# Cross-attention and expert layer: scores ahead of the weighing, a scaling moved to ScalarE, GpSimd's list and the turn from attention to experts reordered

### What is the reference?

```python
# per sequence; H = 256, 16 heads of 16
q, k, v = layernorm(x) @ Wq.T + bq, ctx @ Wk.T + bk, ctx @ Wv.T + bv
probs = softmax(where(mask, clip(q k^T / 4), -50))
delta = rs * ((probs @ v) @ Wo.T + bo)
x = x + (delta - mean(delta)) / sqrt(var(delta) + eps) * gamma + beta
h2 = layernorm(x)
combine = top-2 of softmax(h2 @ gate_w.T), renormalised
expert = sum_e (gelu(h2 @ wd[e].T + bd[e]) * combine[e]) @ wu[e].T + combine @ bu
x = x + expert + gelu(h2 @ ws_d.T + bs_d) @ ws_u.T + bs_u
```

### What was edited?

In each chunk the scores of the third and fourth sequences come ahead of the weighing of the first and second, with explicit waits for the banks and buffers that they share. The scaling and centring of a delta go from VectorE to ScalarE (`scale_delta`, two activations for a chunk), and VectorE is left with a product by gamma and a sum, each over the whole chunk. ScalarE copies the values in four instructions for a chunk where there were eight. GpSimd's list of a chunk is put in another order, it makes one more coefficient for a delta, and its share of the expert rests goes to VectorE. In the last chunk both transposes of group 0 come together, the delta of chunk 4 is added there, and in group 0 the work of the three engines is put in another order. Six products of a zeroed buffer run on TensorE before the first keys (`WARM = 6`, a constant that was there and unused). The hunks that declare or drop buffers and semaphores are left out below.

```diff
...
@@ -37,7 +36,7 @@
 XB_OF = {c: n for n, cs in enumerate(XB) for c in cs}
-DELTA_IN = {3: 0, 4: 1, 5: 2, 6: 3}
+DELTA_IN = {3: 0, 4: 1, 5: 2, 6: 3, 7: 4}
 C_BQ, C_BK, C_BV, C_BD, C_BS, C_RS = 0, KT, 2 * KT, 3 * KT, 3 * KT + PM, 3 * KT + PM + 1
...
@@ -344,15 +344,17 @@
-            def scores(b0, slot):
+            def scores(c, b0):
+                if b0:
+                    pe.wait_ge(e_ready, BPC * c + b0)
                 for b in (b0, b0 + 1):
...
                                           kt_sb[rows, hf, b, :, :].rearrange("p r s -> p (r s)"),
-                                          qbd[rows, slot, hf, :, b * S:(b + 1) * S])
+                                          qbd[rows, c % 2, hf, :, b * S:(b + 1) * S])
                 done.then_inc(s_psum, 1)
@@ -405,7 +407,7 @@
                     pe.wait_ge(k0_ready, 2)
-                scores(0, c % 2)
+                scores(c, 0)
                 if c == 0:
@@ -416,12 +418,11 @@
                     transpose_h2(0)
+                    transpose_h2(1)
+                scores(c, 2)
                 pe.wait_ge(vbd_ready, c + 1)
...
                 weigh(c, 1)
-                scores(2, c % 2)
-                if not nxt:
-                    transpose_h2(1)
                 if c:
@@ -529,8 +530,7 @@
                         add(o, gc_hi[:, m, tok], wup_lo[:, m, :])
-                pe.wait_ge(gc_lo_ready, (PM - 1) * (g + 1))
-                pe.wait_ge(gc_lo2_ready, g + 1)
+                pe.wait_ge(gc_lo_ready, PM * (g + 1))
                 for n, (o, tok) in enumerate(tiles):
@@ -546,8 +546,11 @@
                     transpose_h2(2 * g + 3)
-                combine_to_rows(g)
+                if g:
+                    combine_to_rows(g)
                 down(g, 2)
+                if g == 0:
+                    combine_to_rows(g)
                 if not nxt:
@@ -559,6 +562,9 @@
+            pe.wait_ge(warm_set, 1)
+            for n in range(WARM):
+                matmul(b_pv[:, 0:CH], dent[:, 0:P], dent[:, :])
             pe.wait_ge(wk_in, 16)
@@ -638,17 +644,19 @@
                 act.wait_ge(v_psum, c + 1)
+                to = vbd[:, c % 2].rearrange("p (g n) q r d -> p n r g q d", n=2)
+                src = b_q[:, :].rearrange("p (g r q d) -> p r g q d", g=2, r=2, d=HD)
                 for n in rows:
                     for par in range(2):
-                        for g in range(BPC // 2):
-                            src = b_q[S * n:S * n + S, g * H + par * P:g * H + par * P + P]
-                            done = nc.scalar.activation(vbd[S * par:S * par + S, c % 2, 2 * g + n, :, par, :],
-                                                        src.rearrange("p (q d) -> p q d", d=HD), ACT.Copy)
+                        done = nc.scalar.activation(to[S * par:S * par + S, n, par],
+                                                    src[S * n:S * n + S, par], ACT.Copy)
                 if rows[-1] == 1:
...
                 act.wait_ge(s_psum, BPC // 2 * c + b // 2 + 1)
+                if b > 1:
+                    act.wait_ge(p_ready, BPC * c + b - 1)
                 src = b_rows[:, :].rearrange("p (r b h q) -> p b r h q", r=2, b=2, h=KT)
@@ -659,6 +667,9 @@
                 exp(c, 1)
+                if not nxt:
+                    take_h2t(0)
+                    take_h2t(1)
                 if c:
@@ -668,8 +679,6 @@
                     take_q(c + 1, (c + 1) % 2)
-                else:
-                    take_h2t(0)
                 exp(c, 2)
@@ -682,11 +691,21 @@
                     normalise2(2)
-                    take_h2t(1)
+                    normalise2(3)
                     take_logits(0)
-                    normalise2(3)
+                    scale_delta(5)
+                if 1 < c < NCH - 1:
+                    scale_delta(c - 2)
                 if 0 < c < NCH - 2:
                     take_ht(c + 2)
+            def scale_delta(c):
+                act.wait_ge(coef_o, c + 1)
+                for t in range(TPC):
+                    n = c * TPC + t
+                    done = nc.scalar.activation(tile(y_sb, c, t), tile(y_sb, c, t), ACT.Identity,
+                                                bias=nmc_d[:, n:n + 1], scale=coef_d[:, n:n + 1])
+                done.then_inc(u_ready, 1)
@@ -732,8 +751,11 @@
                     take_h2t(2 * g + 3)
-                take_combine(g)
+                if g:
+                    take_combine(g)
                 gelu(g, 2)
+                if g == 0:
+                    take_combine(g)
                 if not nxt:
@@ -749,6 +771,9 @@
                         normalise2(c)
+                if g == 0:
+                    scale_delta(6)
+                    scale_delta(7)
@@ -852,18 +877,12 @@
-                dve.wait_ge(coef_o, c + 1)
-                for t in range(TPC):
-                    n = bass.ds(c * TPC + t, 1)
-                    done = V.scalar_tensor_tensor(u_sb[:, t, :], tile(y_sb, c, t), mean_o[:, n],
-                                                  gamma_sb, ALU.subtract, ALU.mult)
-                done.then_inc(u_ready, 1)
                 dve.wait_ge(u_ready, c + 1)
-                for t in range(TPC):
-                    n = bass.ds(c * TPC + t, 1)
-                    done = V.scalar_tensor_tensor(tile(y_sb, c, t), u_sb[:, t, :], coef_d[:, n],
-                                                  tile(x_sb, c, t), ALU.mult, ALU.add)
-                done.then_inc(y_ready, 1)
+                rows = chunk(y_sb, c).rearrange("p (t d) -> p t d", d=H)
+                V.tensor_tensor(rows, rows, gamma_sb.unsqueeze(1).broadcast_to([P, TPC, H]),
+                                ALU.mult).then_inc(weighed_delta, 1)
+                dve.wait_ge(weighed_delta, c + 1)
+                V.tensor_tensor(chunk(y_sb, c), chunk(y_sb, c), chunk(x_sb, c), ALU.add).then_inc(y_ready, 1)
@@ -906,7 +925,8 @@
                     split_h2t(0)
-                if c in DELTA_IN:
+                    split_h2t(1)
+                elif c in DELTA_IN:
                     add_delta(DELTA_IN[c])
@@ -919,9 +939,12 @@
                 if last:
-                    split_h2t(1)
+                    add_delta(DELTA_IN[c])
                 if c:
                     take_delta(c - 1)
+                if last:
+                    y_stats(DELTA_IN[c])
+                if c:
                     delta_stats(c - 1)
@@ -1007,27 +1030,29 @@
             def mix(g):
-                nxt, after = g < NG - 1, g < NG - 2
+                nxt = g < NG - 1
                 if g == 0:
                     combine(0)
+                    take_delta(NCH - 1)
                 else:
...
                     write(2 * g - 1)
-                if after:
-                    add_delta(2 * g + 4)
-                    y_stats(2 * g + 4)
+                if g == 1:
+                    add_delta(6)
+                    y_stats(6)
                 if nxt:
...
                 if g == 0:
-                    take_delta(NCH - 1)
+                    add_delta(5)
+                    y_stats(5)
                     delta_stats(NCH - 1)
-                if after:
-                    add_delta(2 * g + 5)
-                    y_stats(2 * g + 5)
+                if g == 1:
+                    add_delta(7)
+                    y_stats(7)
                 for m in range(PM):
                     weigh_experts(g, m)
-                for m in (0, 1, 3):
+                for m in range(PM):
                     rest_of_weighed(g, m)
@@ -1142,12 +1167,16 @@
                 pool.wait_ge(p_veo, c + 1)
-                G.tensor_copy(mean_o[:, bass.ds(c * TPC, TPC)].unsqueeze(2), mvo[:, :, 0:1]).then_inc(mvo_free, 1)
+                G.tensor_scalar(nm_o[:, :].unsqueeze(2), mvo[:, :, 0:1], -1.0, 0.0, ALU.mult,
+                                ALU.add).then_inc(mvo_free, 1)
                 pool.wait_ge(mvo_free, c + 2)
...
                 G.tensor_tensor(coef_d[:, bass.ds(c * TPC, TPC)], pwo[:, :],
-                                rs[:, 0:1].broadcast_to([P, TPC]), ALU.mult).then_inc(coef_o, 1)
+                                rs[:, 0:1].broadcast_to([P, TPC]), ALU.mult).then_inc(p_coef, 1)
+                pool.wait_ge(p_coef, c + 1)
+                G.tensor_tensor(nmc_d[:, bass.ds(c * TPC, TPC)], nm_o[:, :], coef_d[:, bass.ds(c * TPC, TPC)],
+                                ALU.mult).then_inc(coef_o, 1)
                 pool.wait_ge(coef_o, c + 1)
@@ -1180,15 +1209,12 @@
                     coef_x(2)
-                if c:
-                    rest_of_attention(c - 1)
-                if c < NCH - 2:
-                    rest_of_ctx(c + 2)
-                if c == 0:
+                    rest_of_ctx(2)
                     rest_of_projection(1, wo_hi, wo_lo, wo_sb)
                     rest_of_projection(2, wv_hi, wv_lo, wv_sb)
-                if 0 < c < 3:
-                    coef_x(c + 2)
+                else:
+                    rest_of_attention(c - 1)
+                    add_beta(c - 1)
                 if c == 2:
```

(31 more changed lines are left out.)

### What did one profiled run look like?

The page is one execution under the profiler, slowest core; times in us unless marked ns, Lnnn a source line. Parts: engine busy times, 40 slices in busy tenths (PEclk is TensorE's granted clock), DMA queues, the critical chain, the costliest instruction groups (busy, mean ns, idle before and its releaser), DMA issues.

```text
span 181.0 us, 4444 instructions
## 1 busy us (share of the span) xinstructions
PE 162.5 (90%) x1712; PEld 136.3 (75%) x1712; DVE 139.7 (77%) x394; ACT 118.3 (65%) x260; POOL 81.9 (45%) x128
## 2 busy tenths in 40 slices
PE   0799989999998999989997797869999999999991
PEld 0587759989797898978986475549986987796890
DVE  0828868799899798977976778999899972884752
ACT  3068679998887889787986484439086728705700
POOL 2361571285796867868975034273222400230110
PEclk9999999999999999999999999996999999999999
DMA  5959530020100200000000000000030002003003
GB/s 190 360 174 313 217 126 5 0 62 0 62 2 4 58 4 4 0 0 5 5 0 4 0 0 0 0 4 2 0 116 4 0 29 87 4 0 116 0 2 118
DMA packets 7135, 9.39 MB, mean 52 GB/s; under 512 B 625, under 2 KB 5194, under 8 KB 7114
## 3 DMA queue, kind: packets, MB, share of 16 engines
q1 hardware_dynamic: 6826, 8.58, 14.0%
q10 hardware_dynamic: 288, 0.52, 0.9%
HBM read 7.01 MB, written 2.10 MB: 50 GB/s over the span
## 4 chain that ended last, share of the span: by engine, by line
PE 60%; DVE 16%; POOL 11%; ACT 5%; issue 3%; DMA 3%; SPq 0%; POOLq 0%
PE bank L266 27%; PE bank L525 14%; PE bank_s L266 13%; PE bank L516 3%; DVE p_sb L814 3%; DMA ctx_sb<-in_ctx_t 3%; ACT qbd L615 2%; DVE y_sb L864 2%; PE bank L276 2%; POOL x_sb L1133 2%; POOL ctx_lo L1118 1%; POOL ctxn_lo L1124 1%; DVE u_sb L858 1%; DVE ctxn L829 1%; ACT e_sb L653 1%
## 5 line engine op out<-in xcount | busy, mean ns | idle before, releaser
L721 ACT ACTIVATE g_sb<-bank_s,const_sb 128x512 f32<-128x512 f32 x16 | 11.0, 686 | 18.6 <-PE bank_s L266 18.5
L814 DVE TENSOR_SCALAR p_sb<-e_sb,e_cap 128x512 f32<-128x512 f32 x32 | 17.6, 580 | 4.8 <-ACT e_sb L653 4.6
L653 ACT ACTIVATE e_sb<-bank_s 128x512 f32<-128x512 f32 x32 | 17.6, 604 | 4.9 <-PE bank_s L266 4.9
L627 ACT ACTIVATE kt_sb<-bank,bk_par,const_sb 128x256 f32<-128x256 f32 x30 | 14.8, 604 | 6.6 <-PE bank L266 6.6
L525 PE MATMUL bank<-wup_hi,gc_hi 128*128 128x256 f32 x64 | 17.4, 305 | 1.4 <-ACT gc_hi L726 1.4
L266 PE MATMUL bank_s<-qbd,kt_sb 64*128 64x128 f32 x256 | 18.6, 285 | 0.0
L266 PEld LDWEIGHTS bank_s<-qbd,kt_sb 64*128 64x128 f32 x256 | 15.5, 187 | 2.5 <-issue 1.8
L615 ACT ACTIVATE qbd<-bank,bq_place,const_sb 128x256 f32<-128x256 f32 x30 | 14.5, 564 | 3.8 <-PE bank L266 3.7
L525 PE MATMUL bank<-wup_lo,gc_hi 128*128 128x256 f32 x64 | 16.9, 301 | 0.0
L1215 POOL TENSOR_TENSOR gc_lo<-g_sb,gc_hi 128x512 fp32r<-128x512 f32 x4 | 5.9, 1480 | 23.4 <-ACT gc_hi L726 23.4
L645 ACT ACTIVATE vbd<-bank 64x128 f32<-64x128 f32 x64 | 13.9, 267 | 2.6 <-PE bank L266 2.3
(11 more groups left out here) (166 smaller groups left out, 485.6 us busy)
## 6 DMA issues: line engine op xcount, KB each, us to landing
ctx_sb<-in_ctx_t SPq DMA_DIRECT2D x8, 256.0 KB, 2.7
out_y<-y_sb SPq DMA_DIRECT2D x8, 256.0 KB, 2.3
x_sb<-in_x SPq DMA_DIRECT2D x1, 1024.0 KB, 6.5
x_sb<-in_x SPq DMA_DIRECT2D x2, 256.0 KB, 4.5
x_sb<-in_x SPq DMA_DIRECT2D x1, 512.0 KB, 6.8
wdn_sb<-in_wdn SPq DMA_DIRECT2D x1, 512.0 KB
wup_sb<-in_wup SPq DMA_DIRECT2D x1, 512.0 KB
bgb_sb<-in_rows_bgb SPq DMA_DIRECT2D x1, 384.0 KB, 5.9
```

What stands on the lines that cost most here:

```text
L627: done = nc.scalar.activation(kt_sb[:, hf, :, par, :], src.rearrange("p (b s) -> p b s", s=S), ACT.Identity, bias=bk_par[:, hf, par:par + ...
L653: nc.scalar.activation(e_sb[:, b % 2, :].rearrange("p (h r q) -> p r h q", h=KT, r=2), src[:, b % 2], ACT.Exp, scale=SCORE_SCALE).then_inc ...
L721: nc.scalar.activation(g_sb[:, m, :], b_d[m % 2][:, :], ACT.Gelu, bias=vec_sb[:, C_BD + m:C_BD + m + 1]).then_inc(g_ready, 1)
L814: V.tensor_scalar(p_sb[:, b, :, :, :].rearrange("p h j s -> p (h j s)"), e_sb[:, b % 2, :], e_cap[:, bass.ds(c * BPC + b, 1)], E_LO, ALU.m ...
```

### What were the times without the change?

| what | value |
|---|---|
| time, median of 3 | 182.9 us |
| time of the profiled execution, its span | 182.81 us, 181.0 us |
| TensorE (PE) busy | 162.5 us, 90% |
| VectorE (DVE) busy | 139.7 us, 77% |
| ScalarE (ACT) busy | 118.3 us, 65% |
| GpSimd (POOL) busy | 81.9 us, 45% |
| chain that ended last | PE 60%, DVE 16%, POOL 11%, ACT 5%, DMA 3% |
| PE waited for the first chunk's context data | 5.9 us |
| PE waited for POOL's rest of the attention (`ctxn_lo`) | 1.4 us in two waits |
| ACT, two tiles of 128x256 normalised by scale and bias (`normalise2`) | 1.09 us |
| ACT, one copy of a block of the values (L645) | 267 ns, 8 in a chunk |

### What was predicted before the run?

The prediction took TensorE to bound the kernel, with its idle time and slow stretches to be won: 1.2 + 1 + 1.2 + 2.2 + 1 - 0.6 = 6.0 us, giving 176.9 us, 8 times in 10 within 173.8 to 180.5 us.

### Did it help?

Change in run time: -5.2%.

The kernel after takes 173.19 us (median of four executions, 172.78 to 173.64) where the kernel before takes 182.57 us. The ratio is 0.9483, with a 95% interval of 0.9442 to 0.9524: 9.4 us less.

What follows compares the result with a forecast made beforehand.

Steps and rivals of the forecast that it cites:

- 1 - 0.6 us: Inner chunks: 1 us won from GpSimd's order, less 0.6 us charged over all chunks for ScalarE's added work.
- The start: Before the first keys: six idle products may raise TensorE's clock; up to 1.9 us possible, 1.2 us counted.
- GpSimd's stalls: Waits for the attention's rest, 1.4 us in the table: GpSimd's new order frees most of two, 1 us.
- The scaling on ScalarE: Each chunk: ScalarE gains 1.1 us, saves about half on value copies, stands near 10.5 of 11.3 us; 0.6 us charged overall.
- The five waits of 1.3 us: Five inner chunks: nearly full ScalarE makes TensorE wait about 1.3 us in each, ending at 184.5 us; chance of slower 0.06.
- 1.2 us for the last chunk: Last chunk, where TensorE idles 2.6 of 11.33 us: 1.2 us expected as part of the turn to the experts.
- 2.2 us for the way to the up products: Group 0, limited by VectorE: one delta with statistics, 2.7 us, moves into the last chunk; 2.2 us expected.
- The clock: Group 0's up products, 7.52 us at mean clock 0.77: 1 us of the 1.6 us above a later group's 5.9 us.

### Why was the forecast too small?

The forecast, 176.9 us from a sum of 6.0 us, named the right places but sized most of its terms too small; the kernel after took 173.2 us, 9.4 us less than before. The profiled executions differ by 9.8 us, so 3.8 us are missing in the sum: 1.5 us in the inner chunks (counted at 1 - 0.6 us, 1.9 measured), 0.8 us at the start, 0.6 us in the clock and 1.1 us in places counted at nothing, less 0.2 us at the turn. The largest step that failed is the inner chunks: the stall was read too small from a list of waits, and a price was set on ScalarE's new work that no chunk paid. The measured gain has three main parts: 2.0 us at the start, 1.9 us in the inner chunks, and 4.8 us at the turn from the last chunk to the experts, of which 1.6 us are TensorE's clock.

**The start: counted at 1.2 us, 2.0 us measured.** The forecast took the idle products to end 2 us ahead of the first keys and discounted the gain for that. It counted a product as one instruction of 0.47 us; the profile shows two for each, twelve in 4.36 us, up to 0.3 us ahead of the keys. The first eight instructions of the keys then took 1.97 us where they had taken 3.75, and the granted clock reads 1.00 in both kernels there, so the pace is shown and its cause is not. Without the idle products the kernel took 175.4 us, 2.0 us more.

**GpSimd's stalls: counted at 1 us, 1.9 us measured.** The forecast read 1.4 us from TensorE's waits for the rest of the attention and took most of it. It took the inner chunks to keep TensorE busy all the time, from a row that covers the one chunk of three without a stall. The chunks themselves say more: in the kernel before, chunks 3 and 5 took 12.07 and 11.80 us and chunk 4 took 10.96 us, so the stalls cost 1.95 us. A wait in that list is the idle time of the matmul row, whose modelled end covers part of what the weight loads wait; the row of the weight loads lists 1.9 us for the same two waits. With GpSimd's list alone back in the old order the kernel took 177.7 us, 4.1 us more: the two stalls came back, and the first of them grew to 2.3 us with a fall of TensorE's clock behind it.

**The scaling on ScalarE: charged 0.6 us, in truth the part that makes the new order bearable.** The forecast saw ScalarE nearly full and feared waits. It was nearly full (busy 10.4 of 10.9 us in an inner chunk), but TensorE was busy for all of the 43.3 us of chunks 3 to 6. The five waits of 1.3 us that the forecast named as the way to slower did not come; added to its 176.9 us they would give 183.4 us, not the 184.5 it named. It missed VectorE. The new order of GpSimd runs three long passes beside VectorE's caps (the limiting of the exponentials) and deltas, and each stretches the other: two scalings that take 0.88 us alone took 2.92 us. With the scaling back on VectorE the kernel took 178.3 us; caps and delta took 5.7 us of VectorE in a chunk where the change has 4.3 us, and VectorE was busy 11.95 of 12.23 us. With both the scaling and GpSimd's order undone it took 176.5 us, less than with either, and its chunks had the very lengths of before. So these are one gain of about 2 us in two halves, and either half alone is worse than none.

The Trainium skill, page "SBUF — State Buffer", section "Who interferes with whom", states that a VectorE instruction with two inputs in SBUF and a GpSimd instruction that reads SBUF contend, and calls the contention for their shared ports an exclusive lock. The trace agrees where it can be read: a product over a chunk began 0.16 us behind a pass of GpSimd and ended 0.54 us behind that pass's end, having taken 1.78 us instead of 0.68. GpSimd's next pass began inside that product and took 1.61 us, where a pass of its kind took 1.27 us in the kernel before.

**The turn: the sum about right, its reason wrong.** The forecast counted 1.2 us for the last chunk and 2.2 us for the way to the up products, since a delta of 2.7 us (2.5 us in the rows it names) left group 0 for VectorE's free time in the last chunk; 1.55 and 1.66 us were measured. That the sum of 3.4 us came near the 3.2 us measured was luck. With that delta put back into group 0 the time was 173.6 us, not told apart from after: VectorE works with hardly a gap from the last chunk to the first weighing, and there it does not matter where in the list the delta stands. What the traces show is that the gaps are gone: from the last chunk's first scores to the up products VectorE was busy 22.8 of 28.1 us before and 23.4 of 24.9 us after, with more work in less time. The gaps were waits for TensorE's sums of the weights (2.3 us), for ScalarE's rounded transposes (1.3 us) and for its exponentials (1.2 us). With the lists of the last chunk and of group 0 and the scores in their old order the stretch took 26.7 us, so 1.9 of its 3.2 us are theirs; with the lists alone undone 25.7 us, and with the scores alone undone 24.95 us, nothing; so neither half gives the 1.9 us by itself. With the scaling and GpSimd's order undone the stretch took 25.1 us, 0.3 us more. The rest of the other 1.3 us was not taken apart.

**The clock: counted at 1 us, 1.6 us measured.** TensorE had been idle for 1.4 us just ahead of group 0's up products; they began at 2.4 GHz, ran at 1.2 GHz (a granted clock of 0.50) for about 3 us, and took 7.5 us. Filling that gap in the kernel before with three idle products kept the clock at its upper level and brought them to about 6 us, but the kernel gained only 0.8 us, since VectorE's chain to the next group was nearly as long. After the change TensorE has no wait from these products to those of the next group, and all of the 1.6 us counts. The forecast took 1 us of the 1.6 us and gave no reason for the discount.

**Not foreseen at all:** 0.4 us in the later groups and 0.7 us at the end. No run was made for them. The traces place about 0.1 us for each group in its up products (5.9 us where they took 6.0 us), and 0.6 us behind VectorE's last sum: from there to the end of the span, while the last output is written, 3.2 us passed before and 2.6 us after. The cause of both is open.

### What carries over to other kernels?

Read a stall from the length of repeated stages rather than from the list of waits: the chunks of 12.07 and 11.80 us beside one of 10.96 us gave 1.95 us, and 1.9 us were gained. Before an engine's list is reordered, look at what its long passes will then run against; a reordering that cures one stall can make another engine the limit, and it pays only with the relief of that engine. Test parts in pairs as well: undone alone, two parts of this change cost 4.1 and 4.8 us, and together 2.3 us.

### What was not expected of the hardware?

- The clock of TensorE fell after short idle times inside dense work: with GpSimd's list in the old order, a wait of 2.3 us in a chunk was followed by about 3 us at half clock (a granted clock of 0.50), so the chunk lost 4 us and not 2.3.
- Whether it falls is not fixed by the program: with the last chunk's and group 0's lists in the old order, the kernel took 173.4 and 173.8 us with full clock and 176.1 and 176.3 us with a mean clock of 0.99. A wait of 1.1 us ahead of the up products was followed by full clock in its profiled execution (5.92 us for them); with the scores put back as well, a wait of 1.1 us in the same place was followed by a mean clock of 0.77 (7.45 us).
- How soon the instructions become fast at the start varies too: the same twelve idle instructions took 4.36 to 5.49 us in the profiled executions of eight kernels that begin alike. The Trainium skill, page "TensorE: Matmul & The Clock Gate", section "What's actually happening", states that the number of slow products at the start differs from run to run of one kernel; this agrees.
- The up products of the second and third group took 6.0 us or a little more in the four kernels that hold the buffer of the old deltas (`u_sb`) and 5.9 us in the seven without it. It was seen, not tested.
